# Convolution and gated MLP: the start of the convolution cut into smaller pieces, matmuls on zeros ahead of it, filter parts on GpSimd, PSUM copies behind casts

### What does this kernel compute?

```python
def _conv(x, filt):                      # x (4, 4096, 1024), filt (2048,)
    pad = seq + L - 1
    fx = jnp.fft.rfft(xt, n=pad, axis=-1)
    ff = jnp.fft.rfft(filt[::-1], n=pad)
    conv = jnp.fft.irfft(fx * ff, n=pad, axis=-1)[:, :, L - 1:L - 1 + seq]
    return jnp.swapaxes(conv, 1, 2)

def _ffn(x):                             # weights are -1, 0 or 1, with a scale for each output
    h = silu(tlin(x, w1_w, w1_s)) * tlin(x, w2_w, w2_s)      # 1024 -> 4096
    h = gelu(tlin(h, h1_w, h1_s))                            # 4096 -> 4096
    h = gelu(tlin(h, h2_w, h2_s))                            # 4096 -> 4096
    return tlin(h, w3_w, w3_s)                               # 4096 -> 1024

x = layernorm(x + _conv(x, filt))
x = layernorm(x + _ffn(x))
```

### What was edited?

- The identity is no longer a DMA of its own from ScalarE's queue but block 0 of the filter array, ahead of the 17 blocks. The blocks of the first eight are in another order, so that the first five of the array (identity and four) suffice for the first filter difference.
- The first piece of x (128 x 1024) is loaded, cast and subtracted as two halves of 512 columns. The filter arrives in three transfers (5, 4 and 9 blocks) instead of two.
- TensorE runs 20 matmuls of 512 columns on zeros, in a buffer that is used later, before its first product. Nothing reads their result.
- The filter differences of the first tap group are made in four steps, each followed by its split. Those of the second tap group, with block 16, and later the bf16 rest of blocks 0 to 15, are made by GpSimd instead of VectorE.
- TensorE takes the second tap group of tiles Z2 and Q2 ahead of its products of P3. On ScalarE the cast of P2 comes ahead of two PSUM copies, in the loop the cast of P stands ahead of `p_even` and `snap_q`, and `p_even(0)` comes ahead of the cast of A6. VectorE makes the sum for Q2 ahead of the split of Z2, `p_odd` comes behind the split of P, and `p_odd(0)` behind that of B6.

```diff
-NF = 17
+NF = 18
 NXF = 3
+WARM = 20
...
-    Fst = es_f.enter_context(nc.sbuf_tensor("Fst", [128, NF, 128], F32))
+    Fall = es_f.enter_context(nc.sbuf_tensor("Fst", [128, NF, 128], F32))
     es_f.close()
+    eye, Fst = Fall[:, 0, :], Fall[:, 1:NF, :]
+    cb("eye_room", [128, 128], F32)
...
+    zero = xe[9][:, 0, 0, 0:512]
...
-        def product(pair, fh, fl, e, c, first, stop, chained=False):
+        def product(pair, fh, fl, e, c, first, stop, chained=False, halves=range(2)):
 
             h, l = e[0][:, c, :], e[1][:, c, :]
-            for g in range(2):
+            for g in halves:
                 o = slice(g * 512, (g + 1) * 512)
                 t.matmul(pair[:, o], fh, h[:, o], start=first, stop=False, skip_group_check=chained)
                 t.matmul(pair[:, o], fh, l[:, o], start=False, stop=False, skip_group_check=chained)
                 mm = t.matmul(pair[:, o], fl, h[:, o], start=False, stop=stop, skip_group_check=chained)
             return mm
 
-        def wtap(pair, f, kh, e, c, first, stop, chained=False):
+        def wtap(pair, f, kh, e, c, first, stop, chained=False, halves=range(2)):
 
             last = 17 if f >= 4 else 16
             fh, fl = (Fh[:, last, :], Fl[:, last, :]) if kh == 2 else (Wh[:, kh, f, :], Wl[:, kh, f, :])
-            return product(pair, fh, fl, e, c, first, stop, chained)
-
-        def w_tile(pair, kind, n, taps, chained=False):
+            return product(pair, fh, fl, e, c, first, stop, chained, halves)
+
+        def w_tile(pair, kind, n, taps, chained=False, only=(0, 1, 2)):
 
             live = [(kh, c) for kh in range(min(taps, NG - n) - 1, -1, -1) for c in range(2) if kh < 2 or c == 0]
             for i, (kh, c) in enumerate(live):
+                if kh not in only:
+                    continue
                 if kh == 0 and c == 0:
                     t.wait_ge(s_lo, split_no[kind, n])
                 f = {"Z": 4 + c, "Q": 2 * c + 1, "P": 2 * c}[kind]
@@ -334,31 +341,41 @@
                 mm = product(pp[q % 4], Fh[:, f, :], Fl[:, f, :], parts(kind, m + k), c, i == 0, i == len(live) - 1)
             mm.then_inc(s_ab, 1)
 
+        t.wait_ge(s_zero, 1)
+        for i in range(WARM):
+            t.matmul(pp[3][:, 0:512], zero[:, 0:128], zero[:], start=True, stop=True)
         z3 = parts("Z", 3)
-        t.wait_ge(s_fp, 1)
-        for c in range(2):
-            t.wait_ge(s_lo, split_no["Z", 3, c])
-            mm = wtap(pp[1], 2 * c, 0, z3, c, c == 0, c == 1)
-            if c == 1:
-                mm.then_inc(s_zb, 1)
-            if c == 0:
+        for g in range(2):
+            if g == 0:
+                t.wait_ge(s_fp, 1)
+            t.wait_ge(s_lo, split_no["Z", 3, 0, g])
+            wtap(pp[1], 0, 0, z3, 0, True, False, halves=[g])
+            if g == 0:
                 t.wait_ge(s_fp, 2)
-            wtap(pp[0], 4 + c, 0, z3, c, c == 0, False)
+            wtap(pp[0], 4, 0, z3, 0, True, False, halves=[g])
+        t.wait_ge(s_fp, 3)
+        t.wait_ge(s_lo, split_no["Z", 3, 1])
+        wtap(pp[1], 2, 0, z3, 1, False, True).then_inc(s_zb, 1)
+        t.wait_ge(s_fp, 4)
+        wtap(pp[0], 5, 0, z3, 1, False, False)
+        t.wait_ge(s_fw, 1)
+        w_tile(pp[2], "Z", 2, 3, only=(1,))
+        w_tile(pp[3], "Q", 2, 2, only=(1,))
         for c in range(2):
             t.wait_ge(s_lo, split_no["P", 3, c])
             mm = wtap(pp[0], 2 * c, 0, parts("P", 3), c, False, c == 1)
         mm.then_inc(s_zp, 1)
-        t.wait_ge(s_fp, 3)
         for n in (2, 1, 0):
             a, b = pp[n % 2 * 2 ^ 2], pp[(n % 2 * 2 ^ 2) + 1]
             if n == 1:
                 t.wait_ge(s_pev, 2)
             elif n == 0:
                 t.wait_ge(s_pev, 3)
-            w_tile(a, "Z", n, 3).then_inc(s_zq, 1)
+            only = (0,) if n == 2 else (0, 1, 2)
+            w_tile(a, "Z", n, 3, only=only).then_inc(s_zq, 1)
             if n == 0:
                 t.wait_ge(s_podd, 1)
-            w_tile(b, "Q", n, 2).then_inc(s_zb, 1)
+            w_tile(b, "Q", n, 2, only=only).then_inc(s_zb, 1)
             t.wait_ge(s_snap, 3 - n)
             w_tile(a, "P", n, 3, True).then_inc(s_zp, 1)
         t.wait_ge(s_flo, 1)
...
-        def split_filter(fh, fl, src, fin):
-
-            v.drain()
-            v.tensor_copy(fh, src)
-            v.drain()
-            v.tensor_sub(fl, src, fh).then_inc(fin, 1)
-
-        def w_filter(kh):
-
-            a = 8 * kh
-            v.tensor_sub(Wf[:, kh, 0:4, :], Fst[:, a:a + 4, :], Fst[:, a + 4:a + 8, :])
-
-        def q_filter(kh):
-
-            v.drain()
-            v.tensor_sub(Wf[:, kh, 4:6, :], Wf[:, kh, 1:4:2, :], Wf[:, kh, 0:4:2, :])
-
-        def lo(kind, i, c=slice(None)):
+        def w_filter0(c):
+
+            f = slice(2 * c, 2 * c + 2)
+            v.drain()
+            v.tensor_sub(Wf[:, 0, f, :], Fst[:, 4 * c:4 * c + 2, :], Fst[:, 4 * c + 2:4 * c + 4, :])
+            v.drain()
+            v.tensor_copy(Wh[:, 0, f, :], Wf[:, 0, f, :])
+            v.drain()
+            v.tensor_sub(Wl[:, 0, f, :], Wf[:, 0, f, :], Wh[:, 0, f, :]).then_inc(s_fp, 1)
+
+        def q_filter0(c):
+
+            v.tensor_sub(Wf[:, 0, 4 + c, :], Wf[:, 0, 2 * c + 1, :], Wf[:, 0, 2 * c, :])
+            v.drain()
+            v.tensor_copy(Wh[:, 0, 4 + c, :], Wf[:, 0, 4 + c, :])
+            v.drain()
+            v.tensor_sub(Wl[:, 0, 4 + c, :], Wf[:, 0, 4 + c, :], Wh[:, 0, 4 + c, :]).then_inc(s_fp, 1)
+
+        def lo(kind, i, c=slice(None), g=None):
             e, d = parts(kind, i)
-            v.wait_ge(s_hi, split_no[(kind, i) if isinstance(c, slice) else (kind, i, c)])
-            v.tensor_sub(d[:, c, :], home(kind, i)[:, c, :], e[:, c, :]).then_inc(s_lo, 1)
+            o = slice(None) if g is None else slice(g * 512, (g + 1) * 512)
+            key = (kind, i) + (() if isinstance(c, slice) else (c,)) + (() if g is None else (g,))
+            v.wait_ge(s_hi, split_no[key])
+            v.tensor_sub(d[:, c, o], home(kind, i)[:, c, o], e[:, c, o]).then_inc(s_lo, 1)
 
         def p_sum3(c):
 
             v.wait_ge(s_xfirst[1][c], 16)
-            v.wait_ge(s_hi, split_no["Z", 3, c])
             v.tensor_add(raw(0)[:, c, :], raw(0)[:, c, :], raw(1)[:, c, :]).then_inc(s_sum, 1)
...
+        v.memset(zero, 0.0).then_inc(s_zero, 1)
         v.memset(eps[:], 1e-5).then_inc(s_eps, 1)
         v.wait_ge(s_fld[0], 16)
-        v.wait_ge(s_const, 16)
-        v.tensor_add(Fst[:, 0, :], Fst[:, 0, :], eye[:])
-        v.drain()
-        w_filter(0)
-        split_filter(Wh[:, 0, 0:4, :], Wl[:, 0, 0:4, :], Wf[:, 0, 0:4, :], s_fp)
-        lo("Z", 3, 0)
-        q_filter(0)
-        split_filter(Wh[:, 0, 4:6, :], Wl[:, 0, 4:6, :], Wf[:, 0, 4:6, :], s_fp)
+        v.tensor_add(Fst[:, 0, :], Fst[:, 0, :], eye)
+        w_filter0(0)
+        lo("Z", 3, 0, 0)
+        q_filter0(0)
+        lo("Z", 3, 0, 1)
+        v.wait_ge(s_fld[1], 16)
+        w_filter0(1)
         lo("Z", 3, 1)
         p_sum3(0)
+        q_filter0(1)
         p_sum3(1)
         lo("P", 3, 0)
         lo("P", 3, 1)
-        v.wait_ge(s_fld[1], 16)
-        w_filter(1)
-        q_filter(1)
-        v.drain()
-        v.tensor_copy(Wh[:, 1, :, :], Wf[:, 1, :, :])
-        v.tensor_copy(Fh[:, 16, :], Fst[:, 16, :])
-        v.drain()
-        v.tensor_sub(Wl[:, 1, :, :], Wf[:, 1, :, :], Wh[:, 1, :, :])
-        v.tensor_sub(Fl[:, 16, :], Fst[:, 16, :], Fh[:, 16, :])
-        v.drain()
-        v.tensor_scalar_mul(Fh[:, 17, :], Fh[:, 16, :], -1.0)
-        v.tensor_scalar_mul(Fl[:, 17, :], Fl[:, 16, :], -1.0).then_inc(s_fp, 1)
-        for n in (2, 1, 0):
+        landed(load_o1(5))
+        q_sum(2)
+        lo("Z", 2)
+        p_sum(2)
+        lo("Q", 2)
+        lo("P", 2)
+        for n in (1, 0):
             lo("Z", n)
             q_sum(n)
             p_sum(n)
             lo("Q", n)
-            if n < 2:
-                p_odd(n + 1)
             lo("P", n)
+            p_odd(n + 1)
         a_sum(7)
         b_sum(6)
-        v.wait_ge(s_fhi, 1)
-        v.tensor_sub(Fl[:, 0:16, :], Fst[:, 0:16, :], Fh[:, 0:16, :]).then_inc(s_flo, 1)
         lo("A", 7)
         a_sum(6)
+        lo("B", 6)
+        v.wait_ge(s_flo, 1)
         p_odd(0)
-        lo("B", 6)
         lo("A", 6)
...
-        def hi(kind, i, c=slice(None)):
+        def hi(kind, i, c=slice(None), o=slice(None)):
             e, _ = parts(kind, i)
-            s.activation(e[:, c, :], home(kind, i)[:, c, :], AF.Copy).then_inc(s_hi, 1)
+            s.activation(e[:, c, o], home(kind, i)[:, c, o], AF.Copy).then_inc(s_hi, 1)
...
-        s.dma_start(eye[:], eye_h).then_inc(s_const, 16)
         s.wait_ge(s_eps, 1)
 
         s.activation(warm[:], eps[:], AF.Copy)
 
-        for c in range(2):
-            s.wait_ge(s_xfirst[0][c], 16)
-            hi("Z", 3, c)
+        for g in range(2):
+            s.wait_ge(s_xhalf[g], 16)
+            hi("Z", 3, 0, slice(g * 512, (g + 1) * 512))
+        s.wait_ge(s_xfirst[0][1], 16)
+        hi("Z", 3, 1)
```

(73 more changed lines are left out.)

### Where does the old version spend its time?

One profiled execution on the slowest core, in us unless ns is written; L12 is line 12 of the kernel. 1 busy time (PEld: TensorE's weight loads), 2 busy tenths in 40 slices (PEclk: granted clock), 3 DMA queues, 4 the chain that ended last, 5 costly groups with the idle time before them and its releaser, 6 DMA issues.

```text
span 2417.6 us, 30672 instructions; the slowest of 8 cores (2412.2 to 2417.6 us)
## 1 busy us (share of the span) xinstructions
PE 2389.3 (99%) x11036; PEld 1080.7 (45%) x11036; DVE 1324.6 (55%) x2151; ACT 500.5 (21%) x735; POOL 187.7 (8%) x359
## 2 busy tenths in 40 slices
PE   7999999999999999999999999999999999999998
PEld 3444444444444444444444444444444444444443
DVE  7897666545454845454417666554545854545416
ACT  4333333111111111111101333111111111111100
POOL 0000000000000000000100000000000000000100
PEclk9999999999999999999999999999999999999999
DMA  6574445555555555555693544555555555555591
GB/s 212 181 206 127 80 79 88 86 87 87 88 88 88 88 87 88 88 88 88 105 209 98 88 79 79 89 88 88 87 88 88 87 88 88 88 87 87 99 197 70
DMA packets 86307, 247.55 MB, mean 102 GB/s; under 512 B 24064, under 2 KB 24192, under 8 KB 86160
## 3 DMA queue, kind: packets, MB, share of 16 engines
q0 software_dynamic: 51008, 185.69, 45.2%
q1 hardware_dynamic: 35008, 59.84, 8.1%
q10 hardware_dynamic: 144, 0.07, 0.0%
HBM read 404.95 MB, written 20.97 MB: 176 GB/s over the span
## 4 chain that ended last, share of the span: by engine, by line
PE 95%; DVE 2%; DVEq 1%; ACT 1%; issue 1%; DMA 0%; ACTq 0%; SPq 0%
PE pp L475 64%; PE pp L403 9%; PE pp L396 8%; PE pp L498 7%; PE pp L296 2%; PE pp L298 2%; PE pp L297 2%; DVEq L862 1%; DVE Rf L863 0%; DMA stg<-x 0%; DVEq L558 0%; DVE xe L548 0%; DVE stg L559 0%; ACT xe L881 0%; DVE bsw L865 0%
## 5 line engine op out<-in xcount | busy, mean ns | idle before, releaser
L475 PE MATMUL pp<-R,ws 128*128 128x512 bf16 x5120 | 1146.8, 379 | 0.0
L475 PEld LDWEIGHTS pp<-R,ws 128*128 128x128 bf16 x5120 | 501.0, 98 | 604.1
L730 DVE TENSOR_TENSOR ws<-wq 128x512 bf16<-128x512 bf16 x256 | 108.3, 423 | 686.3 <-PE pp L475 656.3
L475 PE MATMUL pp<-R,wq 128*128 128x512 bf16 x2048 | 483.8, 379 | 0.0
L475 PEld LDWEIGHTS pp<-R,wq 128*128 128x128 bf16 x2048 | 200.4, 98 | 241.6
L1033 ACT ACTIVATE tb<-pp 128x512 f32<-128x512 f32 x64 | 38.3, 598 | 1046.2 <-PE pp L475 1046.2
L1154 POOL DMA_DIRECT2D wq<-h x256 | 135.1, 528 | 1410.3 <-PE pp L475 1356.0
L403 PE MATMUL pp<-R,wq 128*128 128x512 bf16 x1024 | 242.0, 379 | 0.0
L985 ACT ACTIVATE R<-tb,scl_sb 128x512 bf16<-128x512 f32 x256 | 177.3, 718 | 227.4 <-DVE tb L761 189.6
L498 PE MATMUL pp<-R 128*128 128x512 bf16 x1024 | 221.3, 379 | 0.0
L732 DVE TENSOR_TENSOR ws<-wq 128x1024 bf16<-128x1024 bf16 x256 | 175.0, 684 | 0.0
(11 more groups left out here) (108 smaller groups left out, 1398.5 us busy)
## 6 DMA issues: line engine op xcount, KB each, us to landing
wq<-h POOLq DMA_DIRECT2D x256, 512.0 KB, 5.1
wq<-w POOLq DMA_DIRECT2D x64, 512.0 KB, 5.3
stg<-x SPq DMA_DIRECT2D x22, 1024.0 KB, 7.1
R<-w POOLq DMA_DIRECT2D x32, 512.0 KB, 21.0
Rf<-x1f SPq DMA_DIRECT2D x16, 512.0 KB, 24.4
out<-Rf SPq DMA_DIRECT2D x32, 256.0 KB, 2.3
x1b<-x1b SPq DMA_DIRECT2D x16, 256.0 KB, 7.4
x1f<-x1f SPq DMA_DIRECT2D x8, 512.0 KB, 7.6
```

The lines of the kernel that those rows point to most:

```text
L475: mm = t.matmul(bank(7 * rr + j), w[:, b * 128:(b + 1) * 128], R[:, a, 4 * q + b, :], start=q == 0 and b == 0, stop=q == 3 and b == 3)
L730: v.tensor_add(e[:, 0:512], quad(0, 1), quad(3, 4))
```

### How fast was the old version?

| what | value |
|---|---|
| median of 3 runs | 2419.53 us (2419.08 to 2421.88) |
| profiled execution, its own time | 2419.12 us |
| span of the profiled execution, slowest core (core 3) | 2417.6 us |
| spans of the other cores | 2412.2 to 2416.8 us |
| TensorE busy (matmul) | 2389.3 us, 99% |
| VectorE busy | 1324.6 us, 55% |
| ScalarE busy | 500.5 us, 21% |
| GpSimd busy | 187.7 us, 8% |
| share of the chain that ended last, TensorE | 95% |
| share of it in L475, the hidden layers | 64% |

### What happened to the run time?

New time over old: 1.0015, so close to no change.

| | median | lowest | runs |
|---|---|---|---|
| before | 2420.16 us | 2419.08 us | 17 |
| changed | 2424.09 us | 2421.74 us | 17 |

The ratio is 1.0015, with a 95% interval of 1.0008 to 1.0022: the change made the kernel slower by 0.15%, which is less than the 0.2% that the forecast set as the bound of no change. The forecast was 2411.5 us, with a range of 2406 to 2417 us.

What follows compares the result with a forecast made beforehand. TensorE was taken to bound the kernel from the hidden layers on. Gains of 2.7, 1.5, 4.4 and 1.8 us sum to 10.4 us; less 2.4 us for new waits, 8 us come off: 2411.5 us, range 2406 to 2417.

Steps and rivals of the forecast that it cites:

- The first product comes sooner: Start, first split piece of x: landing about 1.5 us forward, 1.2 us of cast and subtraction saved; 2.7 us.
- The later waits go: TensorE's waits for a second split (1.2 us), the filter's rest (1.2) and the PSUM copy (2.0) vanish; 4.4 us.
- The zeros spare the half pace: Twelve matmuls behind the first split piece: half their spacing spared, 2.5 us, counted as 1.5 us since data may be late.
- 1.8 behind the later gap: Behind the last of the later waits: without the gap the granted clock should not fall (0.91 over 20 us); 1.8 us.
- The 2.4 us for new waits early on: Early in the kernel: 2.4 us taken off the gain for waits on x's second piece and GpSimd's unpriced filter part.
- came off the end: First 90 us: whatever TensorE waits less there should shorten the whole time, since its work is fixed.
- The strongest way to the other side: At about 20 us: slow GpSimd filter parts, TensorE waits over 10 us, clock falls; about 2425 us; chance of slower 0.08.

### Why was the prediction wrong?

**The main cause of the measured outcome.** TensorE waits 10 to 11.5 us on the slowest cores for the filter part of the second tap group, and two parts of the change make this wait together. The first gives the part to GpSimd, as a chain of nine short instructions, at a time when VectorE is busy with fp32 sums and subtractions of its own: beside a VectorE that was held idle the chain took 7.0 us on a core, beside the working one 17.2 us on the same core. The second is TensorE's new order, which puts the products of P3, 12 matmuls that are ready sooner, behind this wait. Put alone into the kernel before, the move to GpSimd cost 12 us (2430.7 against 2418.8 us). In the changed kernel, 2424.1 us, undoing the order alone gave back most (2418.8 us), moving the part back to VectorE alone gave less (2421.3 us), and both together brought 2417.8 us.

The lost time of TensorE up to the end of the convolution, on the slowest core of each profile (us):

| | before, core 3 | changed, core 1 | filter part on VectorE and P3 first, core 7 | before with only the filter part on GpSimd, core 6 |
|---|---|---|---|---|
| start of the first product | 13.4 | 8.8 | 8.9 | 12.2 |
| matmuls at half pace, x 0.214 | 21: 4.5 | 22: 4.7 | 0: 0 | 29: 6.2 |
| waits behind the first product, to 50 us | 1.2 | 13.4 | 8.9 | 11.9 |
| waits later | 3.2 | 0 | 0 | 3.4 |
| first matmul behind the convolution at | 222.3 | 226.7 | 218.3 | 233.4 |

**The first product comes sooner: right, and undersized.** 2.7 us were counted; it came at 8.8 us instead of 13.4, 4.6 us sooner. But the early start buys little. TensorE begins on the second tap group at 24.1 us before (core 3), and at 24.0 to 25.3 us with the filter part on VectorE and P3 first: later pieces of x and VectorE's splits set that moment.

**The later waits go: right for 3.2 of 4.4 us.** 1.2 us for a split at 33 us, 1.2 us for the rest of the filter and 2.0 us for the PSUM copy were counted. In the changed kernel TensorE has no wait from 31 us to the end of the convolution, on any core, and from 80 to 100 us its granted clock is 1.00 instead of 0.91. But the first of the three was gone only because TensorE came later: with the filter part on VectorE and P3 first it is back, 1.2 us at 34 us. The other two stay away there. The wait for the PSUM copy (2.0 to 2.2 us) stands in the kernel before with GpSimd's part alone, and in no profile with the rest of the change; that the casts ahead of the copies did it fits, but was not tried alone.

**The zeros spare the half pace: wrong in the kernel as changed.** The first 12 matmuls did run at full pace, 0.38 us each. Then TensorE on the slowest core waited 2.4 us for the next piece, and the following ones ran at half pace again: 22 in all, against 21 before (10 to 22 by core). Without the zeros the kernel took 2420.9 us, no longer than with them. The 3.3 us counted for pace (1.5 at the start, 1.8 behind the later gap) came to -0.2 us on the slowest core, since the wait for GpSimd was followed by ten more matmuls at half pace. With the long wait gone (filter part on VectorE, P3 first) none runs at half pace on the slowest core and 11 at most on the others, so there the term came out; what the zeros have of that was not tried. The Trainium skill, page "TensorE: Matmul & The Clock Gate", section "What's actually happening", ties the rate to how busy TensorE has been; the trace agrees: granted clock 0.50 in the stretch in which it worked 0.17 of 10 us on core 1, and 0.43 us from matmul to matmul behind it.

**The 2.4 us for new waits early on: the step that failed.** The prediction subtracted 2.4 us for new waits early on, with the words that no row prices GpSimd's part. They measured 13.4 us on the slowest core: 10.3 for GpSimd, 2.4 for the next piece of x and 0.7 for a filter difference of the first tap group. Even with GpSimd's part and the order undone 8.9 us stay: 4.4 us for splits of x and its sums, 2.5 us for a filter difference of the first tap group, which VectorE makes behind a sum that waits for a piece of x still on its way, and 2.1 us for the second tap group (9.0 in all, 0.1 of it ahead of the first product). Of the 8.9 us, 1.2 are the old wait at 34 us, so 7.7 us are new, still three times what was counted. So the forecast of 2411.5 us would have been missed by 6 us even then. And of what is saved in the convolution not all came off the end, as was assumed: this kernel's slowest core left it 4.0 us sooner than before (218.3 against 222.3 us), and its span is 2.3 us shorter (2415.3 against 2417.6).

**How the two engines hold each other up.** This is VectorE on core 1 of the changed kernel while GpSimd's last four instructions ran (20.50 to 30.28 us):

```profile
21.52 3.56 DVE L578 TENSOR_TENSOR stg<-stg 128x2048 f32<-128x2048 f32 x1
25.00 2.51 DVE L568 TENSOR_TENSOR xe<-stg,xe 128x2048 bf16<-128x2048 f32 x1
27.60 2.29 DVE L578 TENSOR_TENSOR stg<-stg 128x2048 f32<-128x2048 f32 x1
29.81 2.38 DVE L568 TENSOR_TENSOR xe<-stg,xe 128x2048 bf16<-128x2048 f32 x1
```

and GpSimd beside it:

```profile
20.50 2.43 POOL L1173 TENSOR_TENSOR Wl<-Wf,Wh 128x768 bf16<-128x768 f32 x1
22.89 2.47 POOL L1174 TENSOR_TENSOR Fl<-Fst,Fh 128x128 bf16<-128x128 f32 x1
25.53 2.36 POOL L1176 TENSOR_SCALAR Fh<-Fh 128x128 bf16<-128x128 bf16 x1 [0.17 <-issue]
27.88 2.40 POOL L1177 TENSOR_SCALAR Fl<-Fl 128x128 bf16<-128x128 bf16 x1
```

They go in step. The last three of GpSimd take 0.43 to 0.52 us alone; each ends 0.3 to 0.4 us behind the end of one of VectorE's (25.36 behind 25.08, 27.89 behind 27.51, 30.28 behind 29.89), so each lasts about as long as a whole VectorE instruction. The other way round, VectorE's sum of 2.29 us took 3.56 us when GpSimd's subtraction on 128 x 768 had started ahead of it. The Trainium skill, page "SBUF — State Buffer", section "Who interferes with whom", states that a VectorE instruction with two inputs in SBUF contends with one of GpSimd that reads SBUF, that this sharing is an exclusive lock, and that the order of issue decides who blocks. The trace agrees: all four of VectorE's here have two SBUF inputs, and the wait is one whole instruction. That DMA traffic makes GpSimd slow is refuted: with VectorE held, the chain took 7 us at a DMA share of 1.00. Nor is it ScalarE: on core 1 it was idle from 21.9 to 25.2 us, nearly all the time in which the first of the three took 2.47 us instead of 0.43 (22.89 to 25.36 us). And in the kernel before with only the filter part on GpSimd, a cast of GpSimd on 128 x 768 took its 0.82 us (21.09 to 21.91 us, core 0) while ScalarE ran a cast until 21.7 us and VectorE stood still until 21.8 us.

**The strongest way to the other side**, as the prediction named it, was this mechanism: GpSimd so slow that TensorE waits over 10 us at about 20 us, and the clock falling behind it, at 2425 us. The kernel took 2424.1 us. What was wrong was the weight: 0.77 stood on faster, 0.08 on slower and 0.15 on within 0.2%, where the measured 0.15% lies. The new order on TensorE was not priced at all: with only the products of P3 put ahead again, GpSimd kept its part, the time was 2418.8 us, and the wait for GpSimd was 0 to 1.3 us on seven of eight cores and 7.3 us on the eighth.

**Why the loss differs from run to run.** On core 4 of the changed kernel the chain took 9.3 us (14.18 to 23.50), on core 1 17.3 us. Which engine starts first decides who waits, and the slowest of eight cores sets the time, so the runs spread over 2421.7 to 2426.6 us, against 2419.1 to 2421.9 us before. That the start order makes this difference is read from the traces of the cores; it was not forced in a run.

### What carries over to other kernels?

Price work moved to GpSimd by the instructions that VectorE runs meanwhile: with fp32 operations of two SBUF inputs there, each short GpSimd instruction can last as long as one whole VectorE instruction (0.52 us became 2.4 us), so a chain of nine took 17 us instead of 7. If it must be moved, let nothing wait for it soon, and put all ready work of the waiting engine ahead of that wait, which was worth 5 us here, more than taking the part off GpSimd (2.8 us). An earlier start bought little here, and the matmuls on zeros nothing, since the operands behind the first ones came too late to use either.

### What did the runs show of the hardware that was not expected?

- GpSimd and VectorE hold each other up for whole instructions, both ways: 0.52 us became 2.36 us on GpSimd, 2.29 us became 3.56 us on VectorE. Later in the convolution VectorE lost more: on core 1 its subtraction on 128 x 2048 started at 47.80 us, beside GpSimd's of 46.05 to 50.12 us, and took 4.46 us instead of 2.29. TensorE did not wait for it.
- With VectorE idle, GpSimd is not that slow: 1.64 us for a subtraction on 128 x 768 (VectorE 0.96 us), 0.82 us for the cast of the same size (VectorE 0.56 us). On 128 x 2048 the subtraction took 4.07 us, where VectorE took 2.28 us before. The Trainium skill, page "GPSIMD Engine Reference", section "Elementwise — side-by-side cycle accounting", has a two-input add of this width 1.96 times as long on GpSimd; here it is 1.8 times, for a subtraction with a bf16 operand and result.
- In the kernel before, the granted clock is recorded as 1.00 from 10 to 20 us, although the matmuls from 13.4 to 18.4 us ran at half pace (0.43 us apart). There the record and the spacing disagree, and the pace is taken from the spacing. From 20 to 30 us in the changed kernel, on core 1, the record (0.50) and the spacing behind it (0.43 us at 31 us) agree.
- A wait of about the same length did not always bring the half pace: behind the first wait of the changed kernel the next matmuls ran at half pace on cores 1, 2 and 5 (waits of 2.4, 2.2 and 2.6 us) and at full pace on the other five (1.7 to 2.0 us on four of them, 3.4 us on core 6).
